# Inverse of a row sort: masked copies of each lot issued as two halves

## The chip, the cores and the metric

One core of a Trainium2 chip runs the whole program. The metric is the device time of one execution in microseconds (us); less is better. The kernel before takes 14898.59 us, the median of three runs (14898.33 to 14907.5).

## What is computed

The input x has 32 images of 32 channels of 56 x 56 float32. Four blocks follow one another, each as `x = x + block(normalised x)`: a band-limited cosine transform, a weighting by local similarity over 5 x 5 neighbours, a channel gate, and an attention block. Only the last matters here, and of it the end:

```
idx = argsort(v, axis=-1)                    # v: (b, c, 3136), one row per channel
vs, q1, k1, q2, k2 = all gathered by idx
out1, out2 = two attentions in sorted order
inv = argsort(idx, axis=-1)
out1 = take_along_axis(out1, inv);  out2 = take_along_axis(out2, inv)
out = conv1x1(out1 * out2, w_proj)
...
```

So every row of 3136 values is sorted with four payloads, the attention works in sorted order, and the product of its two outputs is put back to the original order: the inverse of the row sort.

## The kernel before, in words

A row sort is a fixed network of 78 steps of compare and exchange over the 3136 places of a row; `network` makes it, and each step is a list of pieces, a piece being a regular set of pairs (low place, high place at distance d): `nb` blocks at a stride `sb`, in each `ng` groups at a stride `sg`, in each group `w` neighbouring low places. The forward sort stores in DRAM one byte per pair that tells whether it was exchanged (`row_masks`). The inverse needs no comparing: it goes through the 78 steps in reverse and exchanges again where the stored byte says so.

The 1024 rows are 8 tiles of 128 partitions. The inverse works in two rounds (`u_vector`, `u_scalar`, `u_sync`, `u_tensor` with r = 0 and 1) of four tiles (`NP = 4`). The four tiles lie woven in one buffer `uw`: four neighbouring elements are the same place of four tiles, so a run of `w` places is a run of 4w elements, and the four mask bytes of a pair are one 32-bit word.

Each step is cut into two lots (`in_lots`, `lot_rows`), which touch different places: k = 1 is done first, then k = 0. For a lot:

- ScalarE (ACT, `keep`, L1641) copies the low places to `utmp` and raises `u_cp[k]`; it waits until the lots of the step before are done (`u_hi`).
- TensorE (PE, `weave`, L1718) and ACT (`words`, L1632) turn the mask bytes of four tiles into words, `um`, and raise `u_mk`; SyncE loads the bytes.
- VectorE (DVE, `move`) does the lower copy (L1676): where the mask is set, low <- high; it raises `u_lo[k]`. Then it waits for `u_lo[k]`, that is, for the copy that it has just issued, and does the upper copy (L1674): where the mask is set, high <- utmp; it raises `u_hi[k]`.

```
for k in (1, 0):
    dve.wait_ge(u_cp[k], i + 1)
    move(i, k, 0).then_inc(u_lo[k], 1)
    next(beside, None)
    dve.wait_ge(u_lo[k], i + 1)
    move(i, k, 1).then_inc(u_hi[k], 1)
    next(beside, None)
```

`next(beside, None)` issues a slice of other work, if there is any: in round one the attention of the last tile (L1365 to L1391 on DVE), in round two nothing. After the 78 steps PE multiplies by the projection (L1739), and the result is added to x. A last stage, after both rounds, does the inverse of the column sorts in the same manner (`back_vector`), but with two buffers w = 0 and 1 in turn: two lower copies (L1533), then two upper copies (L1539), each of which waits for the lower copy of its own buffer.

The table of pairs gives the sizes. Of the 156 lots of a round, 26 have two pieces (a large one and one of 64 to 256 elements), 130 have one, of 256 to 4220 elements per partition. No code sets an order beyond this: each engine runs its instructions as written.

Of the kernel before, what the change touches and what calls it, by code (L numbers as in the profile page):

```python
# [70 lines left out]
def size(piece):  # L71
    return piece[1] * piece[4] * piece[6]


def pair_views(buf, piece, unit):

    base, nb, sb, j0, ng, sg, w, d = piece
    u = unit
    if sg == 0:
        if sb == 0:  # L80
            lo = (base + j0) * u
            return buf[:, lo:lo + w * u], buf[:, lo + d * u:lo + (d + w) * u]
        r = buf[:, base * u:(base + nb * sb) * u].rearrange("p (b r) -> p b r", r=sb * u)
        return r[:, :, j0 * u:(j0 + w) * u], r[:, :, (j0 + d) * u:(j0 + d + w) * u]
    if sb == 0:
        r = buf[:, (base + j0) * u:(base + j0 + ng * sg) * u].rearrange(
            "p (g two k) -> p g two k", two=2, k=w * u)
        return r[:, :, 0, :], r[:, :, 1, :]
    r = buf[:, base * u:(base + nb * sb) * u].rearrange("p (b r) -> p b r", r=sb * u)
    r = r[:, :, j0 * u:(j0 + ng * sg) * u].rearrange("p b (g two k) -> p b g two k", two=2, k=w * u)  # L90
    return r[:, :, :, 0, :], r[:, :, :, 1, :]


def packed_view(buf, at, piece, unit):

    _, nb, sb, _, ng, sg, w, _ = piece
    r = buf[:, at * unit:(at + size(piece)) * unit]
    if sg == 0:
        return r if sb == 0 else r.rearrange("p (b k) -> p b k", b=nb)
    if sb == 0:  # L100
        return r.rearrange("p (g k) -> p g k", g=ng)
    return r.rearrange("p (b g k) -> p b g k", b=nb, g=ng)
# [64 lines left out]
def lot_at(q, k):  # L167

    if k == 0:
        return 0  # L170
    return 1024 if q < LAST_LEVEL else 576 if q == LAST_LEVEL else 512
# [22 lines left out]
def program(nc, x, wdct_t, keep, ident_in, same_batch, same_head, shifts, sw, gate_w, temp,  # L194
# [4 lines left out]
    with ctx:  # L199
# [46 lines left out]
        def sem(name, scope=ctx):  # L246
            if name not in sems:
                sems[name] = scope.enter_context(nc.semaphore(name))
            return sems[name]
# [57 lines left out]
        parts = [(0, P), (P, O - P)]  # L307
# [664 lines left out]
        SR = len(ROW_NET)  # L972
# [74 lines left out]
        def lot_rows(q, k):  # L1047

            here = lot_at(q, k)
            for piece, at in ROW_LOTS[q][k]:  # L1050
                yield piece, at, here
                here += size(piece)
# [507 lines left out]
        u_cp, u_lo, u_hi = ([sem(f"u_{n}{k}") for k in range(2)] for n in ("cp", "lo", "hi"))  # L1560
# [7 lines left out]
        def tile_of(w):  # L1568
            return uw.rearrange("p (n w) -> p n w", w=NP)[:, :, w]
# [95 lines left out]

        def u_vector(dve, r, beside, slots=SLOTS):

            def move(i, k, side):
                q = SR - 1 - i
                for piece, at, here in lot_rows(q, k):  # L1670
                    lo, hi = pair_views(uw, piece, NP)
                    mask = packed_view(um[i % 2].bitcast(u8), at, piece, NP)
                    if side:
                        last = nc.vector.copy_predicated(hi, mask, packed_view(utmp, here, piece, NP))  # L1674
                    else:
                        last = nc.vector.copy_predicated(lo, mask, hi)  # L1676
                return last

            if r == 0:
                for w in range(NP):  # L1680
                    last = nc.vector.tensor_scalar_mul(weigh[:, w, :], ident[:, :], float(2 ** max(1, 8 * w)))
                last.then_inc(u_wg, 1)
            for i in range(SR):
                dve.wait_ge(u_mk, i + 1)
                for k in (1, 0):
                    dve.wait_ge(u_cp[k], i + 1)
                    move(i, k, 0).then_inc(u_lo[k], 1)
                    next(beside, None)
                    dve.wait_ge(u_lo[k], i + 1)
                    move(i, k, 1).then_inc(u_hi[k], 1)  # L1690
                    next(beside, None)
                for _ in range(4, slots):
                    next(beside, None)
            for _ in beside:
                pass
            for n in range(7 * NP):
                w, i = n // 7, n % 7
                if i == 0:
                    dve.wait_ge(u_x[w % 3], 16 * (w // 3 + 1))
                dve.wait_ge(u_ev, n + 1)  # L1700
                c = slice(448 * i, 448 * i + 448)
                nc.vector.tensor_tensor(u_x3[w % 3][:, c], u_x3[w % 3][:, c], u_pr[w % 2][:, c],
                                        ALU.add).then_inc(u_add, 1)
                if r == 0 and i == 6:
                    dve.wait_ge(u_ld[w], 16)
                    dve.wait_ge(u_mm, 7 * (w + 1))
                    nc.vector.tensor_copy(tile_of(w), u_late[w])
# [207 lines left out]
        def _(dve):  # L1915
# [20 lines left out]
            d_vector(dve, 1, e_vector(dve, 0))  # L1936
            end_round(dve, "dve")
            u_vector(dve, 0, e_vector(dve, 1))
            end_round(dve, "dve")
            u_vector(dve, 1, iter(()))  # L1940
            end_round(dve, "dve")
            with dve.Fori(0, GR):
# [79 lines left out]
```

## Time and profile before

| | us |
|---|---|
| median of three runs | 14898.59 |
| lowest, highest | 14898.33, 14907.5 |
| span of the profiled execution (first to last instruction) | 14884.8 |
| VectorE busy in it | 13771.3 (93%) |
| ScalarE busy | 7130.0 (48%) |
| TensorE busy | 6707.4 (45%) |
| round one, steps and attention, 12115 to 13169 | 1054 |
| round two, steps, 13240 to 14215 | 975 |

The page gives one profiled execution; its own time is known as its span alone. The rounds are the stretches in which the lines L1676 and L1674 run, read off the timeline. Between them and behind the second lie the projection and the stores, at the end the inverse of the column sorts.

How to read a timeline: a row has the start and the duration of an instruction; an "x2" at its end says that two following instructions of the same line are told as one row, by the shape of the first and with the duration from the first's start to the last's end. The end is start plus duration, and the next row can begin before it: the recorded end of an instruction on DVE lies a little after the moment from which the next may start.

### The profile page before, as it was taken

Reading aid. Unit: us, or ns where it says so; the run is one execution under the profiler, and the core shown is the slowest. Engines: PE = TensorE matmul, PEld = TensorE weight load, DVE = VectorE, ACT = ScalarE, POOL = GpSimd, SP = SyncE. Lnnn points to the kernel's source line nnn. Section 1 sums busy time; section 2 is a strip of 40 time slices with the busy share of each in tenths; the row PEclk is TensorE's granted clock in tenths of the full one; section 3 lists DMA queues with packets and bytes.
Section 4 is the critical chain, followed back from the end, with each engine's and each line's share of the span. In section 5 each row is a group of like instructions: output and inputs, shape, how many; then the busy total and the mean of one; then the engine's idle time right before and its main releaser. Section 6 shows DMA issues by size and latency. Waiting matters only on the chain. (4 is left out here: it accounts for less than half of the span.)

```text
span 14884.8 us, 121541 instructions
## 1 busy us (share of the span) xinstructions
PE 6707.4 (45%) x42188; PEld 2746.4 (18%) x42188; DVE 13771.3 (93%) x8241; ACT 7130.0 (48%) x6595; POOL 6008.9 (40%) x4372
## 2 busy tenths in 40 slices
PE   4888825750137327426525724814733014433310
PEld 3444401210012112112111212201211002111100
DVE  4888778999999999999999999999999999989978
ACT  0000023455665665565565565565566555444543
POOL 0000000366666666666666666666666630000000
PEclk9999967885568658768757857856966557666655
DMA  2555532100001001001001000100100011221232
GB/s 46 139 144 144 150 78 67 45 27 13 11 12 45 17 12 42 20 12 39 24 12 35 27 12 31 32 12 25 37 12 11 34 33 50 89 66 55 77 76 66
DMA packets 342586, 699.23 MB, mean 47 GB/s; under 512 B 71006, under 2 KB 275007, under 8 KB 331127
## 3 DMA queue, kind: packets, MB, share of 16 engines
q1 hardware_dynamic: 337398, 675.91, 16.8%
q10 hardware_dynamic: 4544, 15.26, 0.4%
q8 instruction: 342, 5.60, 0.2%
q14 instruction: 302, 2.47, 0.1%
HBM read 480.98 MB, written 209.95 MB: 46 GB/s over the span
## 5 line engine op out<-in xcount | busy, mean ns | idle before, releaser
L1191 DVE COPY_PREDICATED arena<-psum,arena 128x4096 f32<-128x4096 uint32 (+26 forms) x1456 | 4010.8, 2772 | 49.1 <-ACT psum L1151 47.8
L1198 DVE COPY_PREDICATED arena<-psum,arena 128x4096 f32<-128x4096 uint32 (+26 forms) x1456 | 3971.8, 2744 | 42.0
L1017 PE MATMUL psum<-arena,wt 128*32 128x448 f32 x31360 | 3213.3, 571 | 1252.6 <-DMA arena<-xpad 699.4
L1116 POOL TENSOR_TENSOR arena<-arena 128x1024 int32<-128x1024 int32 (+26 forms) x1456 | 2079.8, 1435 | 3066.9 <-DVE arena L1183 3065.9
L1102 POOL TENSOR_TENSOR arena<-arena 128x1024 bf16<-128x1024 f32 (+26 forms) x1456 | 1977.4, 1364 | 3029.1 <-SPq L267 2827.4
L1139 ACT ACTIVATE arena<-arena 128x4096 f32<-128x4096 f32 (+26 forms) x1456 | 3071.6, 2126 | 70.1 <-DVE arena L1198 37.4
L1159 ACT ACTIVATE masks<-psum 128x512 fp8e4<-128x512 f32 (+27 forms) x1256 | 924.1, 736 | 3569.2 <-DVE arena L1198 3568.2
L1108 POOL TENSOR_TENSOR arena<-arena 128x1024 int32<-128x1024 int32 (+26 forms) x1456 | 2008.7, 1386 | 0.0
L1017 PEld LDWEIGHTS psum<-arena,wt 128*32 128x32 f32 x31360 | 1043.1, 115 | 3425.3 <-issue 2316.2
L1407 PE MATMUL psum<-ident,arena 128*112 128x128 f32 x896 | 197.1, 385 | 2444.7 <-ACT arena L1326 1882.2
L1183 DVE TENSOR_TENSOR arena<-arena 128x1024 f32<-128x1024 f32 (+26 forms) x1456 | 1166.1, 814 | 99.3 <-POOL arena L1108 99.2
L1641 ACT ACTIVATE arena<-arena 128x2048 f32<-128x2048 f32 (+28 forms) x364 | 767.1, 2124 | 869.9 <-DVE arena L1674 867.8
L1676 DVE COPY_PREDICATED arena<-arena 128x2048 f32<-128x2048 uint8 (+28 forms) x364 | 973.3, 2690 | 75.9 <-ACT arena L1641 75.9
L1674 DVE COPY_PREDICATED arena<-arena 128x2048 f32<-128x2048 uint8 (+28 forms) x364 | 969.9, 2680 | 10.0
L1151 ACT ACTIVATE psum<-arena 128x512 f32<-128x512 bf16 (+10 forms) x1248 | 912.2, 731 | 0.0
L1718 PE MATMUL psum<-masks,arena 128*128 128x512 fp8e4 (+3 forms) x992 | 324.8, 504 | 1102.2 <-DMA masks<-row_masks 634.0
L1451 PE MATMUL psum<-ident,arena 128*128 128x128 f32 x256 | 70.9, 432 | 1592.4 <-DVE arena L1385 1592.4
L757 PE MATMUL psum<-arena 128*128 128x392 f32 x1664 | 660.6, 544 | 222.0 <-DVE arena L673 201.8
L1463 PE MATMUL psum<-arena 128*128 128x392 f32 x1024 | 569.7, 724 | 212.4 <-ACT arena L1318 80.9
L1407 PEld LDWEIGHTS psum<-ident,arena 128*112 128x112 f32 x896 | 155.1, 199 | 2501.3 <-ACT arena L1326 1892.9
L696 ACT ACTIVATE small<-small 128x1 f32<-128x1 f32 x24 | 4.9, 203 | 1221.3 <-DVE small L578 1221.3
L761 PE MATMUL psum<-arena 128*128 128x392 f32 x1536 | 542.5, 495 | 0.0
(132 smaller groups left out, 7666.8 us busy)
## 6 DMA issues: line engine op xcount, KB each, us to landing
arena<-xpad SPq DMA_DIRECT2D x896, 108.5 KB, 2.4
arena<-simd SPq DMA_DIRECT2D x416, 210.0 KB, 4.2
arena<-simd SPq DMA_DIRECT2D x416, 196.0 KB, 4.3
xpad<-arena SPq DMA_DIRECT2D x8, 1924.0 KB, 8.2
arena<-in_x SPq DMA_DIRECT2D x8, 1568.0 KB, 7.8
x3d<-arena SPq DMA_DIRECT2D x8, 1568.0 KB, 5.2
prodd<-arena SPq DMA_DIRECT2D x8, 1568.0 KB, 5.2
arena<-prodd SPq DMA_DIRECT2D x8, 1568.0 KB, 13.5
```

The costliest lines, as they stand in the source:

```text
L1017: last = nc.tensor.matmul(psum[C * b:C * b + C, n % C_BANKS, 0:CROWS * W], wt[:, g, C * w:C * w + C], cx[i % 2][b][:, y0:y0 + CROWS, x0:x0 ...
L1102: last = nc.gpsimd.tensor_tensor(packed_view(dbuf, here, piece, 1), lo, hi, ALU.subtract)
L1108: last = nc.gpsimd.tensor_tensor(packed_view(stmp, here, piece, 1), lo, hi, ALU.add)
L1116: last = nc.gpsimd.tensor_tensor(hi, packed_view(stmp, here, piece, 1), lo, ALU.subtract)
L1139: last = nc.scalar.activation(packed_view(ptmp, here, piece, NP), pair_views(pay[b], piece, NP)[0], ACT.Copy)
L1151: nc.scalar.activation(pmask[:, at:at + n], dbuf[:, here:here + n], ACT.Relu).then_inc(d_mw[k], 1)
L1159: last = nc.scalar.activation(masks[:, q % 4, lo:hi].bitcast(mybir.dt.float8e4), pmask[:, at:at + hi - lo], ACT.Sign, saturate=False)
L1183: last = nc.vector.tensor_tensor(lo, lo, hi, ALU.min)
L1191: last = nc.vector.copy_predicated(lo, wide_mask(q, k, piece, here), hi)
L1198: last = nc.vector.copy_predicated(hi, wide_mask(q, k, piece, here), packed_view(ptmp, here, piece, NP))
L1674: last = nc.vector.copy_predicated(hi, mask, packed_view(utmp, here, piece, NP))
L1676: last = nc.vector.copy_predicated(lo, mask, hi)
```

## The change

The lower copy of a lot is issued as two halves, and the upper copy as two halves behind them; each upper half waits for its own lower half. Where a lot has two pieces, these are the halves; where it has one, its blocks, else its groups, else its width is divided; where none of these can be divided (three lots of a round) it stays whole. As the semaphore `u_lo` now counts halves, a running count `moved` gives the values to wait for. Both lower halves raise `u_lo`; only the last upper half raises `u_hi`.

```diff
-            def move(i, k, side):
-                q = SR - 1 - i
-                for piece, at, here in lot_rows(q, k):
+            def halves(q, k):
+                rows = list(lot_rows(q, k))
+                if len(rows) > 1:
+                    return rows[:1], rows[1:]
+                (base, nb, sb, j0, ng, sg, w, d), at, here = rows[0]
+                if sb and nb > 1:
+                    n = nb // 2
+                    a, b = (base, n, sb, j0, ng, sg, w, d), (base + n * sb, nb - n, sb, j0, ng, sg, w, d)
+                elif sg and ng > 1:
+                    n = ng // 2
+                    a, b = (base, nb, sb, j0, n, sg, w, d), (base, nb, sb, j0 + n * sg, ng - n, sg, w, d)
+                elif sg == 0 and nb == 1:
+                    n = w // 2
+                    a, b = (base, nb, sb, j0, ng, sg, n, d), (base, nb, sb, j0 + n, ng, sg, w - n, d)
+                else:
+                    return rows, []
+                return [(a, at, here)], [(b, at + size(a), here + size(a))]
+
+            def move(i, k, rows, side):
+                for piece, at, here in rows:
...
+            moved = [0, 0]
...
                     dve.wait_ge(u_cp[k], i + 1)
-                    move(i, k, 0).then_inc(u_lo[k], 1)
+                    parts = [rows for rows in halves(SR - 1 - i, k) if rows]
+                    for rows in parts:
+                        move(i, k, rows, 0).then_inc(u_lo[k], 1)
                     next(beside, None)
-                    dve.wait_ge(u_lo[k], i + 1)
-                    move(i, k, 1).then_inc(u_hi[k], 1)
+                    for n, rows in enumerate(parts):
+                        dve.wait_ge(u_lo[k], moved[k] + n + 1)
+                        last = move(i, k, rows, 1)
+                    moved[k] += len(parts)
+                    last.then_inc(u_hi[k], 1)
                     next(beside, None)
```

In the order of the instructions it shows as follows. DVE before, the first step of round one (L1676 is the lower copy, L1674 the upper one; k = 1 has 1055 pairs and k = 0 has 512, of four elements each), up to the start of the second step:

```order
L1676 COPY_PREDICATED arena<-arena 128x1055x4 [waits u_cp1,u_mk]
L1674 COPY_PREDICATED arena<-arena 128x1055x4 [waits u_lo1]
L1676 COPY_PREDICATED arena<-arena 128x512x4 [waits u_cp0]
L1674 COPY_PREDICATED arena<-arena 128x512x4 [waits u_lo0]
L1676 COPY_PREDICATED arena<-arena 128x527x8 [waits u_cp1,u_mk]
```

The same place on DVE now (L1693 is the lower copy, L1691 the upper one):

```order
L1693 COPY_PREDICATED arena<-arena 128x527x4 [waits u_cp1,u_mk]
L1693 COPY_PREDICATED arena<-arena 128x528x4
L1691 COPY_PREDICATED arena<-arena 128x527x4 [waits u_lo1]
L1691 COPY_PREDICATED arena<-arena 128x528x4 [waits u_lo1]
L1693 COPY_PREDICATED arena<-arena 128x256x4 [waits u_cp0]
L1693 COPY_PREDICATED arena<-arena 128x256x4
L1691 COPY_PREDICATED arena<-arena 128x256x4 [waits u_lo0] x2
```

Four instructions have become eight (the last row stands for two), and between a lower half and its upper half there is now one other copy.

The second place is a lot of round one that has two pieces and work of the attention between its copies (L1381 to L1385), on DVE before:

```order
L1676 COPY_PREDICATED arena<-arena 128x2048 [waits u_cp0]
L1676 COPY_PREDICATED arena<-arena 128x256
L1381 TENSOR_TENSOR arena<-arena,head 128x512 [waits e_ex]
L1382 TENSOR_REDUCE small<-arena 128x1 [waits e_ch]
L1383 TENSOR_SCALAR small<-small 128x1 [waits e_ch]
L1384 RECIPROCAL small<-small 128x1 [waits e_ch]
L1385 TENSOR_SCALAR arena<-arena,small 128x512 [waits e_ch]
L1674 COPY_PREDICATED arena<-arena 128x2048 [waits u_lo0]
L1674 COPY_PREDICATED arena<-arena 128x256
```

And now:

```order
L1693 COPY_PREDICATED arena<-arena 128x2048 [waits u_cp0]
L1693 COPY_PREDICATED arena<-arena 128x256
L1381 TENSOR_TENSOR arena<-arena,head 128x512 [waits e_ex]
L1382 TENSOR_REDUCE small<-arena 128x1 [waits e_ch]
L1383 TENSOR_SCALAR small<-small 128x1 [waits e_ch]
L1384 RECIPROCAL small<-small 128x1 [waits e_ch]
L1385 TENSOR_SCALAR arena<-arena,small 128x512 [waits e_ch]
L1691 COPY_PREDICATED arena<-arena 128x2048 [waits u_lo0]
L1691 COPY_PREDICATED arena<-arena 128x256 [waits u_lo0]
```

Here no instruction is added or moved; the second upper copy has a wait of its own.

## Rows read from the trace of the kernel before

**Rows 1.** Windows, rounds one and two: busy us by engine, PE clock, DMA

```profile
12115.00:13169.00 1054.00, 449.44 (x1372) 188.54 (x1372) 985.71 (x436) 560.46 (x368) 0.00 (x0) 0.67 0.21 63
13240.00:14215.00 975.00, 337.73 (x989) 121.67 (x987) 954.23 (x364) 474.07 (x260) 0.00 (x0) 0.61 0.22 62
```

**Rows 2.** The page, chain that ended last, by line

```profile
DVE arena L1676 6%; DVE arena L1674 3%; DVE arena L1533 1%; DVE arena L1191 1%; DVE arena L1539 1%; PE psum L1739 1%; DMA masks<-img_masks 0%; PE psum L1463 0%; DVE arena L1198 0%; ACT arena L1521 0%; ACT arena L1641 0%; DVE arena L1183 0%;
```

**Rows 3.** Waits, both rounds, with releaser: total us, times, longest

```profile
DVE arena L1676 <- ACT arena L1641: 75.9, 12, 31.0
ACT arena L1641 <- DVE arena L1674: 867.8, 205, 13.4
```

**Rows 4.** Timeline, DVE, round two: start us, duration us, instruction

```profile
13249.06 4.66 DVE L1676 COPY_PREDICATED arena<-arena 128x4220 f32<-128x4220 uint8 x1 [30.96 <-ACT arena L1641]
13253.76 4.65 DVE L1674 COPY_PREDICATED arena<-arena 128x4220 f32<-128x4220 uint8 x1
13258.29 2.39 DVE L1676 COPY_PREDICATED arena<-arena 128x2048 f32<-128x2048 uint8 x1
13260.71 2.35 DVE L1674 COPY_PREDICATED arena<-arena 128x2048 f32<-128x2048 uint8 x1
13262.97 4.64 DVE L1676 COPY_PREDICATED arena<-arena 128x4216 f32<-128x4216 uint8 x1
...
14205.98 4.42 DVE L1676 COPY_PREDICATED arena<-arena 128x4096 f32<-128x4096 uint8 x1
14210.43 4.47 DVE L1674 COPY_PREDICATED arena<-arena 128x4096 f32<-128x4096 uint8 x1
```

**Rows 5.** One line, L1674: count, duration ns min/median/max, first and last start

```profile
L1674 DVE COPY_PREDICATED arena<-arena x364: 207/2435/4801, 12137.4 to 14210.4; 128x2048 f32<-128x2048 uint8 x22, 128x2176 f32<-128x2176 uint8 x12, 128x3584 f32<-128x3584 uint8 x10, 128x1088 f32<-128x1088 uint8 x10
```

**Rows 6.** Timeline, DVE, round one, a lot with work between its copies

```profile
12378.17 4.55 DVE L1676 COPY_PREDICATED arena<-arena 128x3968 f32<-128x3968 uint8 x1
12382.63 0.66 DVE L1381 TENSOR_TENSOR arena<-arena,head 128x512 f32<-128x512 f32 x1
...
12384.44 0.49 DVE L1385 TENSOR_SCALAR arena<-arena,small 128x512 f32<-128x512 f32 x1
12384.84 4.56 DVE L1674 COPY_PREDICATED arena<-arena 128x3968 f32<-128x3968 uint8 x1
```

**Rows 7.** Timeline, DVE, inverse of the column sorts

```profile
14299.29 3.43 DVE L1533 COPY_PREDICATED arena<-masks,arena 128x1456 f32<-128x1456 uint8 x2
14302.59 3.44 DVE L1539 COPY_PREDICATED arena<-masks,arena 128x1456 f32<-128x1456 uint8 x2
14305.91 3.19 DVE L1533 COPY_PREDICATED arena<-arena 128x1344 f32<-128x1344 uint8 x2
```

**Rows 8.** Timeline, DVE, round two, a lot of two pieces

```profile
13373.85 2.77 DVE L1676 COPY_PREDICATED arena<-arena 128x2048 f32<-128x2048 uint8 x2
```

**Rows 9.** Lines by form, DVE, round two: busy us, mean ns | idle before

```profile
L1676 DVE COPY_PREDICATED arena<-arena 128x2048 f32<-128x2048 uint8 x31 | 75.5, 2435 | 1.2 <-ACT arena L1641 1.2
L1676 DVE COPY_PREDICATED arena<-arena 128x4096 f32<-128x4096 uint8 x13 | 60.6, 4662 | 2.9 <-ACT arena L1641 2.9
L1676 DVE COPY_PREDICATED arena<-arena 128x3584 f32<-128x3584 uint8 x9 | 36.8, 4089 | 0.0
L1676 DVE COPY_PREDICATED arena<-arena 128x3072 f32<-128x3072 uint8 x10 | 35.5, 3553 | 0.0
L1676 DVE COPY_PREDICATED arena<-arena 128x2176 f32<-128x2176 uint8 x6 | 15.3, 2549 | 0.0
L1676 DVE COPY_PREDICATED arena<-arena 128x1536 f32<-128x1536 uint8 x5 | 9.3, 1866 | 0.0
L1676 DVE COPY_PREDICATED arena<-arena 128x1792 f32<-128x1792 uint8 x4 | 8.6, 2156 | 0.0
L1676 DVE COPY_PREDICATED arena<-arena 128x1088 f32<-128x1088 uint8 x5 | 6.8, 1368 | 0.0
L1676 DVE COPY_PREDICATED arena<-arena 128x1024 f32<-128x1024 uint8 x5 | 6.5, 1293 | 0.0
```

**Rows 10.** Timeline, ACT, round two

```profile
13258.44 3.72 ACT L1641 ACTIVATE arena<-arena 128x4216 f32<-128x4216 f32 x1 [6.32 <-DVE arena L1674]
13263.10 1.91 ACT L1641 ACTIVATE arena<-arena 128x2048 f32<-128x2048 f32 x1 [0.94 <-DVE arena L1674]
```


## The prediction, made before the change was run

> **What bounds the kernel now.** I first cut the end of the span into stages, to see what each engine does in the two rounds of the inverse row sort. The reader is to see that VectorE (DVE) is busy for 954.23 of 975 us in the second round and for 985.71 of 1054 us in the first, while ScalarE (ACT) and TensorE (PE) have half of that or less [rows 1]. So DVE bounds both rounds. The chain that ended last says the same: its two largest lines are the two masked copies, L1676 and L1674 [rows 2]. Then the list of waits: ACT waits for DVE's upper copies 205 times, 867.8 us in all, and DVE waits for ACT 12 times, 75.9 us, of which 31.0 us is one wait at the start of round two [rows 3]. A microsecond that DVE saves or spends in these rounds therefore reaches the end almost in full.
>
> What the change touches is then read from DVE's timeline, in the steps from one start to the next. A lower copy starts at 13249.06 and lasts 4.66 us, so it ends at 13253.72; its upper copy, which waits for it, starts at 13253.76, 0.04 us **after** that end. The next lot's lower copy, which waits only for ACT's long finished copy, starts at 13258.29, 0.12 us **before** the recorded end at 13258.41. The smaller lot repeats it (+0.03, then -0.09), and so does the last lot of the round (+0.03) [rows 4]. Worked out for all such neighbours of the two rounds, 290 steps from a lower copy to its own upper copy have a mean of +0.037 us, and 296 steps from an upper copy to the next lower copy a mean of -0.103 us. The wait for the copy just issued thus costs 0.037 + 0.103 = 0.14 us each time. That is the pause which the change can remove.
>
> **What is removed.** A round has 78 steps of 2 lots, 156 lots. By the table of pairs 26 lots a round have two pieces already, 127 have one piece that is cut in two, and 3 have one that the new function leaves whole. The trace agrees: 364 instructions on L1674 are 182 a round, 156 + 26 [rows 5]. In round two nothing stands between a lower and its upper copy, so 153 pauses go. In round one 22 lots have work of the attention block there; the upper copy behind it starts at 12384.84, when the work before it ends at 12384.93, so those have no pause to lose [rows 6]. One of the 22 is a lot left whole; 156 - 22 - 2 = 132 pauses go. Together 285 x 0.14 = **39.9 us saved**. This takes it that an upper half whose own lower half finished one instruction ago starts without a pause. A stage of before shows just that: in the inverse of the column sort two lower copies on two buffers are followed by the two upper ones, and the first upper one starts at 14302.59, 0.13 us before the recorded end at 14302.72, although it waits for a lower copy of its own [rows 7]. The rows behind the 22 lots agree.
>
> **What is added.** The columns moved and the masks read stay the same; 127 lots x 2 copies x 2 rounds = 508 more instructions are issued, all on DVE. The 26 lots with two pieces get no more. The price of one is bounded by two kinds of rows. From below: where a lot has two pieces now, the pair of 2048 and 256 elements lasts 2.77 us [rows 8], against 2.435 us for 2048 alone [rows 9]; 256 elements at (4.662 - 2.435) / 2048 = 1.09 ns cost 0.28 us, so the second instruction as such costs 0.335 - 0.28 = 0.05 us. From above: two copies of half the size, less 0.10 us in which they overlap, against one whole copy [rows 9]. 1024 twice against 2048: 2 x 1.293 - 0.10 - 2.435 = 0.05; 1088 against 2176: 0.09; 1536 against 3072: 0.08; 2048 against 4096: 0.11; 1792 against 3584: 0.12. The halves made here have some 500 to 2,100 elements, nearest to these twins, whose mean is 0.09; but a twin compares different steps, with other strides and other work beside it, so I take 0.08, a little toward the lower bound. 508 x 0.08 = **40.6 us added**. The ends for the range are 0.05 (25.4 us) and 0.12 (61.0 us).
>
> **Who waits.** The counts on which ACT and PE wait are raised by the last upper half only, as before, so no consumer is released sooner within a lot. Behind the new wait of the second upper half stands only the next lot on DVE. That wait is for a copy issued two instructions earlier, the same case as in rows 7, so I cost it at nothing. If this cover is absent, it is 0.14 us again. ACT has room: its copy for the large lot takes 3.72 us from 13258.44, thus ends at 13262.16, and DVE needs it at 13262.97 [rows 10, 4]; a saving of a tenth of a microsecond in between does not use that up. The SP queue, PE and GpSimd get no other instruction or order.
>
> **The sum.** -39.9 + 40.6 = +0.7 us. The profiled span is 14884.8 us; the median of the three runs shown, 14898.59 us, lies 13.8 us above it, time outside the span that the change doesn't touch. On the median the forecast is 14898.6 + 0.7, about **14,899 us**. With the two ends: -14.5 (14,884) and +21.1 (14,920). A difference of under 0.2% (29.8 us) can hardly be told from no change here; the three runs alone lie 9 us apart.
>
> **Rivals.**
> 1. *The pause stays, the halves cost (slower).* If the first upper half is still held, because the signal of its own lower half comes too late to be ready when the engine is free, each lot keeps one pause and the 508 instructions come on top: +40.6 us, 14,939 us. It decides as soon as less than (40.6 - 29.8) / 285 = 0.04 of the 0.14 us is saved per lot. For it: some second halves are short (64 to 128 elements), so little time lies between. Against it: rows 6 and 7, where a satisfied wait costs nothing. Chance 0.04. The Trainium skill (VectorE: DVE Perf Modes, section on the DRAIN you can't avoid) says that eight copies take the same time with a semaphore after each as with one after the last, and advises fewer instructions, not fewer semaphores; by that rule nothing is saved and this rival's time results. The trace of before disagrees, with +0.037 against -0.103 us by whether the wait is met.
> 2. *A half costs next to nothing (faster).* If an extra copy costs under (39.9 - 29.8) / 508 = 0.02 us, the saving shows; at zero it is -39.9 us, 14,859 us. For it: the small second pieces at 0.05 come near. Against it: no twin in rows 9 lies under 0.05. Chance 0.04.
> 3. *The gain, or the loss, does not reach the end.* Where DVE waits for ACT (12 times) or, in round one, for PE, a small shift is absorbed. Of the 75.9 us, 31.0 us is the start of a round [rows 3], so perhaps a tenth of the steps are touched; it shrinks both terms by a few microseconds and gives 14,897 to 14,903 us. Chance 0.10, inside "same".
> 4. *The change does less than it says.* The orders shown ahead have the halves and their waits where the words say, and only three lots a round stay whole; chance nil.
>
> **How the numbers follow.** The forecast has 0.82, rival 3 has 0.10, both within 0.2%: same 0.92. Faster by over 0.2% 0.04 (rival 2), slower 0.04 (rival 1). The range takes in the two ends of the unknown price, 14,884 and 14,920, with 2 us below for the spread of runs, and a little less above, since the upper end needs the worst twin for every lot: 14,882 to 14,918 us.
>
> **What would show it right or wrong.** In the profile after, the two copy lines should have 309 instructions a round each instead of 182, and each upper half should start some 0.1 us before the recorded end of what stands ahead of it. If those steps are at +0.03 still, rival 1 holds. The busy time of the two lines is weak evidence by itself, since recorded durations overlap; the measure is the length of round two, from the start of its first lower copy to the end of its last upper copy, 13249.06 to 14214.90 us, 965.8 us now [rows 4]. It should change by 127 x 2 x 0.08 - 153 x 0.14 = -1.1 us, and round one by 20.3 - 132 x 0.14 = +1.8 us. If round two is shorter by over 10 us, the extra copy was over-priced; if it is longer by over 10 us, under-priced, or the pause stayed. Change outside the two rounds would make the whole argument wrong.

## The result, and the profile after

| | kernel before | with the change |
|---|---|---|
| median of 20 runs, us | 14897.93 | 14872.92 |
| lowest, highest | 14887.67, 14907.5 | 14859.52, 14883.9 |
| ratio to before, 95% interval | | 0.9983 [0.9977, 0.999] |
| span of the profiled execution | 14884.8 | 14871.9 |
| round one, first lower copy to end of last upper copy | 1036.8 | 1027.0 |
| round two, the same | 965.8 | 953.4 |
| both rounds | 2002.6 | 1980.4 |

The change saves 25 us, 0.17%. This is inside the 0.2% that the prediction called no change, but it is clear of the spread, and 14,873 us lies 9 us under the lower end of the stated range.

The chain of the profile after still runs through the two copy lines, now L1693 (lower) and L1691 (upper), and the view of one line counts 618 instructions on each instead of the 364 of [rows 5]: 309 a round, as the prediction said.

```profile
DVE arena L1693 6%; DVE arena L1691 5%; DVE arena L1533 1%; DVE arena L1191 1%; DVE arena L1539 1%; PE psum L1763 0%; PE psum L1463 0%; DMA masks<-img_masks 0%; DVE arena L1198 0%; ACT arena L1521 0%; ACT arena L1641 0%; DVE arena L1183 0%; PE psum L1742 0%; ACT arena L1817 0%; PE psum L1418 0%
```

```profile
L1691 DVE COPY_PREDICATED arena<-arena x618: 216/1404/4156, 12145.1 to 14199.8; 128x1024 f32<-128x1024 uint8 x40, 128x2048 f32<-128x2048 uint8 x25, 128x1536 f32<-128x1536 uint8 x16, 128x1792 f32<-128x1792 uint8 x13
```

The waits are as in [rows 3]: no consumer or supplier has become the limit (first DVE's waits, then ACT's).

```profile
DVE arena L1693 <- ACT arena L1641: 78.3, 13, 32.6
```

```profile
ACT arena L1641 <- DVE arena L1691: 848.6, 185, 13.4
```

The timeline of DVE answers to [rows 4]: start, duration, instruction; an "x2" is the two halves told as one row.

```profile
13248.67 4.71 DVE L1693 COPY_PREDICATED arena<-arena 128x2108 f32<-128x2108 uint8 x2 [32.62 <-ACT arena L1641]
13253.25 4.72 DVE L1691 COPY_PREDICATED arena<-arena 128x2108 f32<-128x2108 uint8 x2
13257.80 2.45 DVE L1693 COPY_PREDICATED arena<-arena 128x1024 f32<-128x1024 uint8 x2
13260.07 2.45 DVE L1691 COPY_PREDICATED arena<-arena 128x1024 f32<-128x1024 uint8 x2
13262.35 4.75 DVE L1693 COPY_PREDICATED arena<-arena 128x2104 f32<-128x2104 uint8 x2
...
14193.16 4.50 DVE L1693 COPY_PREDICATED arena<-arena 128x2048 f32<-128x2048 uint8 x2
14197.56 4.53 DVE L1691 COPY_PREDICATED arena<-arena 128x2048 f32<-128x2048 uint8 x2
```

The upper halves start at 13253.25, 0.13 us before the recorded end of the lower ones (13253.38); before it was 0.04 us after. The pause is gone. The lower step, from the first lower copy to the first upper one, fell from 4.70 to 4.58 us; the upper step, to the next lot, went from 4.53 to 4.55 us.

Laid side by side lot by lot in round two (those with no wait for ACT, from one lot's start to the next), the two traces separate the two terms of the prediction:

| lots in round two | count | lower step, us | upper step, us | both |
|---|---|---|---|---|
| two pieces already, nothing added | 25 | -0.125 | -0.006 | **-0.131** |
| one piece, cut in two | 124 | -0.099 | +0.025 | **-0.074** |
| left whole | 3 | +0.028 | +0.004 | +0.031 |

The three lots left whole show how far single lots scatter: one of them alone is 0.08 us longer. A pause gives 0.13 us (0.13 to 0.14 in round two for the lots of two pieces in the other runs where they wait piece by piece), and two extra copies give back 0.131 - 0.074 = 0.057, which is **0.03 us each**. The two rounds sum to 285 x 0.131 - 508 x 0.0285 = 22.9 us, and the traces have 22.2. Nearly all of the saving in the steps thus reaches the end of the rounds. The spans differ by only 12.9 us because round one of the profiled execution after began 7.7 us later (12140.48 against 12132.75) and the stretch between the rounds took 1.7 us longer, neither of which the change touches: 22.2 - 7.7 - 1.7 = 12.8.

### The profile page after: what moved, and what is told of

The parts are those of the page before. It is cut to its first block and busy times, and to the rows that moved or that the text cites. A ratio compares the mean times of both kernels' runs of the same rounds, so it can differ in the third digit from the quotient of the medians.

```text
span 14871.9 us, 122049 instructions
## 1 busy us (share of the span) xinstructions
PE 6706.4 (45%) x42188; PEld 2742.8 (18%) x42188; DVE 13758.6 (93%) x8749; ACT 7124.9 (48%) x6595; POOL 6003.9 (40%) x4372
## 5 line engine op out<-in xcount | busy, mean ns | idle before, releaser
L1191 DVE COPY_PREDICATED arena<-psum,arena 128x4096 f32<-128x4096 uint32 (+26 forms) x1456 | 4011.6, 2772 | 49.2 <-ACT psum L1151 47.8
L1198 DVE COPY_PREDICATED arena<-psum,arena 128x4096 f32<-128x4096 uint32 (+26 forms) x1456 | 3971.9, 2744 | 41.9
L1183 DVE TENSOR_TENSOR arena<-arena 128x1024 f32<-128x1024 f32 (+26 forms) x1456 | 1164.9, 813 | 99.7 <-POOL arena L1108 99.7
L1693 DVE COPY_PREDICATED arena<-arena 128x1024 f32<-128x1024 uint8 (+22 forms) x618 | 988.1, 1659 | 78.4 <-ACT arena L1641 78.3
L1691 DVE COPY_PREDICATED arena<-arena 128x1024 f32<-128x1024 uint8 (+22 forms) x618 | 980.9, 1646 | 0.2
```

What stands on the lines that cost most here:

```text
L1183: last = nc.vector.tensor_tensor(lo, lo, hi, ALU.min)
L1191: last = nc.vector.copy_predicated(lo, wide_mask(q, k, piece, here), hi)
L1198: last = nc.vector.copy_predicated(hi, wide_mask(q, k, piece, here), packed_view(ptmp, here, piece, NP))
```

## Experiments

Three theories stood against one another: A, a pause of about 0.14 us goes per lot and an extra copy costs about 0.03 us; B, the extra copy costs the predicted 0.08 us and the gain came from elsewhere; C, not the wait costs, but the shorter copies run faster. The measure is the two rounds together, read off the first and last copy of each round in each trace, beside the median of all runs. How well this measure repeats is seen in the two kernels of the forward sort below: in the two rounds they have the same code as the changed kernel, and their rounds take 1979.7 and 1980.5 us against its 1980.4. Every kernel below is made from the changed kernel; ratios are to the kernel before, run beside them (medians 14895.24 us for the first, second, fourth and fifth run told here, 14897.93 us for the others).

**The lots of two pieces alone.**

```diff
                 if len(rows) > 1:
                     return rows[:1], rows[1:]
-                (base, nb, sb, j0, ng, sg, w, d), at, here = rows[0]
...
+                return rows, []
```

> Only the 26 lots a round that have two pieces wait piece by piece; the lots of one piece are as in the kernel before, so no instruction is added. Theory A (a pause of 0.14 us per lot goes, an extra copy costs about 0.03 us): 26 + 21 = 47 pauses go and nothing is added, -6.6 us against before; the two rounds together, 2002.6 us before and 1980.4 us after the change, should last 1996. Theory B (the pause is as in A, the extra copy costs the 0.08 us of the prediction, and the measured gain came from elsewhere): also -6.6 us. Theory C (the wait is not what costs; the shorter copies themselves run faster): no change, 2002.6 us.

Measured: rounds of 1034.8 and 962.1 us, together **1997.0**; median 14882.76 us, ratio 0.9994 [0.9985, 1.0004]. The time alone can't be told from no change; the rounds are as A and B said, -5.7 us for 47 pauses, 0.12 us each. A lot of two pieces in its round two, lower and upper copy, and the next lot:

```profile
13370.55 2.77 DVE L1681 COPY_PREDICATED arena<-arena 128x2048 f32<-128x2048 uint8 x2
13373.20 2.77 DVE L1679 COPY_PREDICATED arena<-arena 128x2048 f32<-128x2048 uint8 x2
13375.85 2.46 DVE L1681 COPY_PREDICATED arena<-arena 128x2048 f32<-128x2048 uint8 x1
13378.35 2.43 DVE L1679 COPY_PREDICATED arena<-arena 128x2048 f32<-128x2048 uint8 x1
```

The same lot in the kernel before, both copies and the next lot:

```profile
13373.85 2.77 DVE L1676 COPY_PREDICATED arena<-arena 128x2048 f32<-128x2048 uint8 x2
13376.65 2.76 DVE L1674 COPY_PREDICATED arena<-arena 128x2048 f32<-128x2048 uint8 x2
13379.31 2.44 DVE L1676 COPY_PREDICATED arena<-arena 128x2048 f32<-128x2048 uint8 x1
```

There the upper copy started at 13376.65, 0.03 us after the recorded end of 13376.62; now the same two instructions stand closer, and the upper one starts at 13373.20, 0.12 us before the end of 13373.32. The whole lot behind it still has its pause (13378.35 against an end at 13378.31). C, which wanted no gain here, falls.

**All halves, but the first upper half waits for both lower ones.**

```diff
-                        dve.wait_ge(u_lo[k], moved[k] + n + 1)
+                        dve.wait_ge(u_lo[k], moved[k] + len(parts))
```

> All halves are issued as in the change, but the first upper half waits for both lower halves, so it waits for the copy issued just before it. Theory A: the 285 pauses are back and the 508 extra copies stay, 508 x 0.033 = +17 us against before, the two rounds together 2019 us. Theory B: 508 x 0.08 = +41 us against before, 2043 us. Theory C: the gain of the change stays, 1980 us.

Measured: rounds of 1043.7 and 976.6 us, together **2020.3**; median 14913.06 us, ratio 1.0012 [1.0002, 1.0021], so slower than before by 18 us. A said 2019, B 2043, C 1980. The halves alone cost (2020.3 - 2002.6) / 508 = 0.035 us each (0.042 in round two, 0.027 in round one), and with this one wait in place nothing is gained. Against the changed kernel, which has the same instructions, the wait costs 2020.3 - 1980.4 = 39.9 us, 0.14 us for each of the 285 pauses. Its timeline, start of round two:

```profile
13266.18 4.71 DVE L1693 COPY_PREDICATED arena<-arena 128x2108 f32<-128x2108 uint8 x2 [32.64 <-ACT arena L1641]
13270.92 4.68 DVE L1691 COPY_PREDICATED arena<-arena 128x2108 f32<-128x2108 uint8 x2
13275.50 2.40 DVE L1693 COPY_PREDICATED arena<-arena 128x1024 f32<-128x1024 uint8 x2
13277.93 2.39 DVE L1691 COPY_PREDICATED arena<-arena 128x1024 f32<-128x1024 uint8 x2
```

The pause is back at 13270.92 (+0.03 after the end of 13270.89) and at 13277.93 (+0.03), while 13275.50 comes 0.10 us before an end: the same instructions as after the change, told apart by one wait.

**The lots of one piece alone.**

```diff
                 if len(rows) > 1:
-                    return rows[:1], rows[1:]
+                    return rows, []
```

> The counterpart of the run with the two-piece lots alone: only the lots of one piece are cut and wait half by half, those of two pieces wait as in the kernel before. Theory A (pause 0.14 us, extra copy 0.033 us, the parts add up): (285 - 47) x 0.14 = 33.3 us saved, 508 x 0.033 = 16.8 us added, -16.5 us against before; the two rounds together 1986 us. Theory B (extra copy 0.08 us): 40.6 - 33.3 = +7 us, 2010 us.

Measured: rounds of 1028.9 and 956.9 us, together **1985.8**; median 14875.84 us, ratio 0.9987 [0.9977, 0.9997]. A said 1986, B 2010. With the first run it adds up: 5.7 + 16.8 = 22.5 us against 22.2 for the whole change.

**Quarters instead of halves.**

```diff
-                return [(a, at, here)], [(b, at + size(a), here + size(a))]
+                return [(a, at, here), (b, at + size(a), here + size(a))]
...
+                return [[x] for half in cut(rows[0]) for x in cut(half)]
```

> The lots of one piece are cut into four instead of two; each upper quarter waits for its own lower quarter. About 1016 more copies than with halves, 1524 more than before. Theory A, with a price that doesn't depend on the length: 1524 x 0.033 - 39.9 = +10 us against before, the two rounds together 2013 us. Theory B: 1524 x 0.08 - 39.9 = +82 us, 2085 us. Theory C: faster than the halves, under 1980 us.

Measured: rounds of 1046.5 and 976.6 us, together **2023.1**; median 14914.3 us, ratio 1.0014 [1.0004, 1.0024]. A said 2013, B 2085, C under 1980. There are 123033 - 121541 = 1492 instructions more than before; with the 285 x 0.13 = 37 us of the pauses they cost (2023.1 - 2002.6 + 37) / 1492 = 0.039 us each, a little more than A's price of 0.033. A second cut covers no further pause, so it is loss alone. One lot of four pieces a side in its round two:

```profile
13289.67 4.83 DVE L1696 COPY_PREDICATED arena<-arena 128x1040 f32<-128x1040 uint8 x4
13294.40 4.78 DVE L1694 COPY_PREDICATED arena<-arena 128x1040 f32<-128x1040 uint8 x4
```

**A cut near 7 to 1 where the lot allows it, the small part last.**

```diff
-                    n = nb // 2
+                    n = nb - max(1, nb // 8)
...
-                    n = ng // 2
+                    n = ng - max(1, ng // 8)
...
-                    n = w // 2
+                    n = w - w // 8
```

> The lots of one piece are cut near 7 to 1 instead of in the middle, the small part last, so a copy of some 130 to 500 elements lies between a lower part and its upper part. Theory A: a short copy covers the pause as well as a long one, and the price is the same, -22 us against before, the two rounds together 1980 us. Theory B: as after the change. If the signal of the first lower part comes too late behind a short copy, part of the pause is back: up to +36 us over the halves, 2016 us. If the price falls with the length of the smaller part, less than 1980 us.

Measured: rounds of 1028.3 and 955.2 us, together **1983.5**; median 14874.68 us, ratio 0.9987 [0.9978, 0.9997]. About 3 us from the halves. The cut is near 7 to 1 (6 to 14) in 194 of the 254 lots that are cut, 2 or 3 to 1 in 30, and in the middle as before in 30. A short copy covers the pause too: in the lots without other work between their copies the upper part starts 0.05 us or more before the recorded end of the lower one, with last parts from 32 elements up. A short part is no cheaper. In its round two the upper part starts before the lower one's end (13270.99 against 13271.06):

```profile
13266.39 4.67 DVE L1693 COPY_PREDICATED arena<-arena 128x3696 f32<-128x3696 uint8 x2
13270.99 4.65 DVE L1691 COPY_PREDICATED arena<-arena 128x3696 f32<-128x3696 uint8 x2
```

So A holds. The last two runs take it to the forward row sort, where DVE has the same pair of copies (L1191 lower, L1198 upper) in 8 tiles, and 1220 of them with a mean step of +0.034 us from the recorded end of the lower to the start of the upper.

**Forward sort, other work in the pause.** The min of the other lot's values (L1183) is issued between the lower and the upper copy, so nothing is added.

```diff
-                lower_v(s, 0)
                 next(beside, None)
                 lower(s, 0)
                 next(beside, None)
+                lower_v(s, 1)
                 upper(s, 0)
                 next(beside, None)
-                lower_v(s, 1)
                 lower(s, 1)
                 next(beside, None)
+                if s + 1 < SR:
+                    lower_v(s + 1, 0)
                 upper(s, 1)
```

> The change as it is, and in the forward row sort, where the same pause stands between each lower and upper copy, the min of the other lot's values (independent of both copies) is issued between them, so no instruction is added. Theory A: 1220 pauses of 0.14 us in the trace of before, up to 171 us less than the change alone, about 14,702 us. If the upper copies that now come later hold ACT up (it has 0.6 to 1.2 us less for its next copy), part of it is given back: between 14,702 and 14,870 us. Theory C (the wait is not what costs): 14,873 us.

Measured: 14910.55 us, ratio to before 1.0009 [1.0, 1.0019], 38 us slower than the change alone: a miss. The pauses did go, but more came in their place. Lines of DVE over the forward sort: busy us, mean ns, then idle before and its releaser. Of the change alone:

```profile
L1191 DVE COPY_PREDICATED arena<-psum,arena 128x4096 f32<-128x4096 uint32 (+26 forms) x1456 | 4011.6, 2772 | 49.2 <-ACT psum L1151 47.8 <-issue 0.9
L1198 DVE COPY_PREDICATED arena<-psum,arena 128x4096 f32<-128x4096 uint32 (+26 forms) x1456 | 3971.9, 2744 | 41.9
L1183 DVE TENSOR_TENSOR arena<-arena 128x1024 f32<-128x1024 f32 (+26 forms) x1456 | 1164.9, 813 | 99.7 <-POOL arena L1108 99.7
```

Of this run:

```profile
L1191 DVE COPY_PREDICATED arena<-psum,arena 128x4096 f32<-128x4096 uint32 (+26 forms) x1456 | 3989.8, 2758 | 145.9 <-ACT psum L1151 142.6
L1198 DVE COPY_PREDICATED arena<-psum,arena 128x4096 f32<-128x4096 uint32 (+26 forms) x1456 | 3982.3, 2753 | 0.3
L1183 DVE TENSOR_TENSOR arena<-arena 128x1024 f32<-128x1024 f32 (+26 forms) x1456 | 1294.6, 902 | 99.3 <-POOL arena L1108 99.3
```

The idle time before L1198, which is the sum of the pauses beyond the recorded ends, fell from 41.9 to 0.3 us. But the lower copies now wait 142.6 us for ACT instead of 47.8, since by the order of the code the upper copy that releases ACT comes later against the next lower copy, and the min itself takes 1294.6 us instead of 1164.9. Counted in steps from one start to the next, with idle time apart, the lower copies' steps fell by 211 us and the upper copies' rose by 26, while the min's rose by 121 and the idle time by 95; with 5 us of other lines this is the 36 us by which the forward sort grew, from 9341.4 to 9377.6 us. Why the min is slower was not tried. GpSimd works on the same values beside it, and by the traces it is busy during 277 us of the min's time in this run and during 148 us after the change. (Recorded spans on GpSimd are rough.) Among mins of one shape, 1 us more of GpSimd beside them goes with 0.5 to 0.7 us more duration, so an estimate from these rows puts 65 to 90 us of the 130 down to it.

**Forward sort, halves.** The same cut, the same waits, 2032 more copies.

```diff
-                for piece, _, here in lot_rows(q, k):
-                    lo, hi = pair_views(pay[b], piece, NP)
-                    last = nc.vector.copy_predicated(lo, wide_mask(q, k, piece, here), hi)
-                last.then_inc(d_lo[k], 1)
+                for rows in halves(q, k):
+                    for piece, _, here in rows:
+                        lo, hi = pair_views(pay[b], piece, NP)
+                        nc.vector.copy_predicated(lo, wide_mask(q, k, piece, here), hi).then_inc(d_lo[k], 1)
...
+                        moved_d[k] += 1
+                        dve.wait_ge(d_lo[k], moved_d[k])
```

> The change as it is, and the same halves with their own waits in the forward row sort too (8 tiles, 2032 more copies). Theory A with the price of the inverse: 1220 x 0.14 - 2032 x 0.033 = 104 us less than the change alone, about 14,769 us. Theory B (0.08 us each): 171 - 163 = 8 us less, 14,865 us.

Measured: **14758.77 us**, ratio 0.9908 [0.9891, 0.9924], 114 us less than the change alone where A said 104 and B 8. The forward sort takes 9223.1 us from its first to its last instruction on DVE, against those 9341.4. Its lines:

```profile
L1210 DVE COPY_PREDICATED arena<-psum,arena 128x1024 f32<-128x1024 uint32 (+22 forms) x2472 | 4062.4, 1708 | 47.1 <-ACT psum L1169 45.9
L1220 DVE COPY_PREDICATED arena<-psum,arena 128x1024 f32<-128x1024 uint32 (+22 forms) x2472 | 4013.1, 1687 | 0.8
L1201 DVE TENSOR_TENSOR arena<-arena 128x1024 f32<-128x1024 f32 (+26 forms) x1456 | 1186.9, 830 | 99.2 <-POOL arena L1126 99.0
```

The idle time before the upper copies is gone here too (0.8 us), the wait for ACT is as it was (45.9 us), and the busy time of the two copies rose by 92 us over 2032 copies, which the pauses that went more than outweigh. This is the fastest kernel of the study.

## Why the prediction was wrong

- **What bounds the rounds: right.** DVE sets their end; what was saved in the steps reached the end, 22 us in the rounds and 25 us in the medians, so rival 3 took next to nothing. One reading was too strong: ScalarE's busy time in round one is 560.46 of VectorE's 985.71 us [rows 1], 57% and not half or less.
- **The pause: right.** Predicted 285 x 0.14 = 39.9 us; the lots of two pieces show 0.131 us, 37.3 us in all, and the run with both halves waited for shows 39.9 us. That run also shows that it depends on the wait alone. What in the engine takes this time no run here shows. The cover was right too: an own wait that is met costs nothing, even behind a short copy. Rival 1 falls. The rule that stood beside it (the Trainium skill, VectorE: DVE Perf Modes, the DRAIN you can't avoid: a semaphore after each operation costs nothing) does not hold here for a wait for the copy just issued: with the same instructions, one wait decides over 40 us, 14872.92 against 14913.06.
- **The price of an extra copy: the step that failed.** The prediction put it at 0.08 us, between 0.05 and 0.12, and so 40.6 us; it measured 0.03 us lot by lot and 0.035 us in the run with both halves waited for, 14 to 18 us in all. The mechanism and the sign of each term were right, but two nearly equal terms stood against each other, so a price that was some 0.05 us too high hid the gain. The prediction's own sign says the same: round two was to change by -1.1 us and round one by +1.8, with over 10 us less in round two meaning an over-priced copy; they changed by -12.4 and -9.8 us.
- **Why the price was too high.** The twins of [rows 9] compared means over different steps: the 13 copies of 4096 elements have durations from 4.42 to 4.76 us by the step they stand in, a spread several times the difference sought. They also took durations from one place and the overlap of 0.10 us from another. In the same lots of round two, whole and halved, the halves together are recorded as 0.191 (lower) and 0.175 us (upper) longer than the whole, near the twins' 0.15 to 0.22; but they overlap by 0.13 us, and the next lot's copy by 0.02 us more than before. In the run with both halves waited for they are 0.155 and 0.147 us longer and overlap by 0.11. Recorded durations and overlaps thus move together, and only the steps from start to start give the price: there the lower step loses 0.099 instead of 0.125 us, and the upper step gains 0.025. The lower bound was also no bound: the 0.05 us left over from the pair in [rows 8] (0.335 - 0.28, so nearer 0.06) is 2.77 less two durations, each worked out from other lots, and an error of 0.02 to 0.03 us there is the whole difference to the price measured.
- **Rival 2 was the right direction.** It asked for a price under 0.02 us to pass 0.2%; at 0.03 to 0.035 the gain, 0.17%, stays just below.
- **The time outside the span: wrong.** The 13.8 us between the span and the median were not time around the span. For the changed kernel each run is listed with its span, and they differ by 1.9 us (14873.79 and 14871.9); for the runs of before beside the experiments it is 2.1 to 2.3 us. By an estimate from these, the profiled execution of before was one about 11 us quicker than the median; the 20 runs of each kernel spread over 20 to 24 us. It cost the forecast nothing, since the same offset stood on both sides.

## What to carry to other kernels

Where VectorE's next instruction waits for the one just issued, compare the step from its recorded end to the next start with the same step where nothing waits: here +0.034 and -0.104 us, a pause of 0.14. One independent instruction in between, even a short one, covered it in every run here. Cut only as often as there is a pause to cover, since each further cut is cost alone, and take the price of a cut from the starts of the same work, whole and in parts, rather than from durations of alike shapes in other places. Other work as cover is not free either: it moves what stands behind it, and whoever waits for that. Other engines were not tried.

## What the runs showed that was not expected

A masked copy cut in two costs 0.03 to 0.04 us more than whole (0.03 by the lots, 0.035 with both halves waited for), a little more when most are cut near 7 to 1 (1983.5 against 1980.4 us for 508 copies, 0.006 us each), and about 0.04 us when cut into four. The recorded durations alone would say more: the two copy lines in the forward sort were busy 92 us longer over 2032 added copies (0.045 us each), though the stage got shorter. The recorded end is not a fixed mark either: with the lots of one piece alone, the halves in round two are recorded as 0.24 us longer than the whole and overlap by 0.16, after the change 0.18 and 0.13, while the lots as a whole became shorter by 0.077 and 0.074 us. And the min of L1183, moved by one place in the order, took 902 instead of 813 ns on the mean.
